# A bank plan and a loop order for the gated expert product of a recurrent block with mixture of experts

**Profiler page.** How to read it: one execution, slowest core, us unless ns; L and a number is a source line. 1 busy time by engine, 2 the same in 40 slices (tenths; PEclk the granted TensorE clock), 3 DMA queues, 4 the chain that set the end, 5 groups by cost and what they waited for, 6 DMA issues and landing times.

```text
span 6209.0 us, 51816 instructions; the slowest of 8 cores (6155.2 to 6209.0 us)
## 1 busy us (share of the span) xinstructions
PE 4213.3 (68%) x16304; PEld 1670.7 (27%) x16304; DVE 2435.4 (39%) x3968; ACT 1267.3 (20%) x1843; POOL 630.7 (10%) x1186
## 2 busy tenths in 40 slices
PE   5556556565656457787778777745778777877785
PEld 1122222121212123333333333312333333333331
DVE  2443333333333343434343434354343434434434
ACT  1233223131313211111111111121111111111112
POOL 1001011111111101011001110100101010101010
PEclk8778888787878678898988988866889888988897
DMA  5444444343435213233223322321223232323241
GB/s 75 67 64 73 66 66 75 52 77 51 78 43 80 31 28 52 39 62 51 48 45 61 51 50 43 61 51 21 48 44 62 51 55 38 67 44 55 38 68 38
DMA packets 179673, 336.62 MB, mean 54 GB/s; under 512 B 19424, under 2 KB 39920, under 8 KB 179280
## 3 DMA queue, kind: packets, MB, share of 16 engines
q0 software_dynamic: 175248, 324.92, 32.3%
q1 hardware_dynamic: 4160, 8.39, 0.4%
HBM read 649.41 MB, written 8.39 MB: 106 GB/s over the span
## 4 chain that ended last, share of the span: by engine, by line
PE 55%; DVE 18%; ACT 11%; DMA 8%; issue 5%; DVEq 1%; ACTq 0%; POOL 0%; POOLq 0%
PE pb L163 55%; DMA w2s<-w 3%; ACT bufA L853 3%; DMA wi<-wi_xh 2%; DVE bufB L868 2%; DVE bufA L858 2%; ACT bufC L882 2%; DMA wi<-wi_gate 2%; DVE sa L486 1%; DVE bufA L877 1%; DVE sa L468 1%; ACT L464 1%; ACT ssf L464 1%; ACT L520 1%; DVE ssqbf L362 1%
## 5 line engine op out<-in xcount | busy, mean ns | idle before, releaser
L163 PE MATMUL pb<-xn,wq 128*128 128x512 bf16 x9216 | 2279.9, 411 | 555.7 <-ACT bufA L853 555.7
L163 PEld LDWEIGHTS pb<-xn,wq 128*128 128x128 bf16 x9216 | 950.6, 104 | 1890.5 <-issue 995.1
L163 PE MATMUL pb<-sxh,wg 128*128 128x512 bf16 x2304 | 594.6, 422 | 360.7 <-ACT ssf L520 342.2
L163 PE MATMUL pb<-a_s,w2s 128*128 128x512 bf16 x2304 | 554.3, 399 | 298.4 <-DVE a_s L908 232.5
L858 DVE SCALAR_TENSOR_TENSOR bufA<-pb,c_b3g,bufA 128x512 f32<-128x512 f32 x256 | 192.2, 751 | 1191.2 <-ACT bufA L853 1168.8
L853 ACT ACTIVATE bufA<-pb,c_b1g 128x512 f32<-128x512 f32 x256 | 175.9, 687 | 2016.5 <-PE pb L163 2004.1
L163 PE MATMUL pb<-sxnbf,wi 128*128 128x512 bf16 x1152 | 329.6, 430 | 241.1 <-DMA wi<-wi_xh 96.3
L163 PEld LDWEIGHTS pb<-sxh,wg 128*128 128x128 bf16 x2304 | 238.2, 106 | 716.9 <-issue 518.1
L163 PEld LDWEIGHTS pb<-a_s,w2s 128*128 128x128 bf16 x2304 | 225.6, 101 | 619.2 <-issue 398.8
L882 ACT ACTIVATE bufC<-bufA 128x512 f32<-128x512 f32 x288 | 181.2, 629 | 784.4 <-DVE bufA L877 784.4
L887 DVE TENSOR_TENSOR bufA<-bufA,bufC 128x512 f32<-128x512 f32 x288 | 199.3, 692 | 242.4 <-ACT bufC L882 242.4
(11 more groups left out here) (145 smaller groups left out, 2965.3 us busy)
## 6 DMA issues: line engine op xcount, KB each, us to landing
wg<-wgates POOLq DMA_DIRECT2D x192, 384.0 KB, 5.3
wq<-w1g POOLq DMA_DIRECT2D x128, 256.0 KB, 3.7
wq<-w3g POOLq DMA_DIRECT2D x128, 256.0 KB, 4.6
wq<-w1l POOLq DMA_DIRECT2D x128, 256.0 KB, 5.8
wq<-w3l POOLq DMA_DIRECT2D x128, 256.0 KB, 6.6
w2s<-w POOLq DMA_DIRECT2D x128, 256.0 KB, 3.7
wi<-wi_xh POOLq DMA_DIRECT2D x96, 256.0 KB, 3.9
wi<-wi_gate POOLq DMA_DIRECT2D x48, 256.0 KB, 3.7
```

What stands on the lines that cost most here:

```text
L163: t.matmul(o, l, r, start=s1, stop=s2),
```

**Starting point.**

| | before |
|---|---|
| time, median of 2 runs | 6525.85 us (6471.72 and 6579.98) |
| the profiled execution's own time | 6210.49 us |
| its span | 6209.0 us (cores 6155.2 to 6209.0) |
| PE, matmuls | 4213.3 us busy, 68% |
| DVE | 2435.4 us, 39% |
| ACT | 1267.3 us, 20% |
| PE granted clock, mean of the slowest core | 0.835 of full |
| the chain that ended last | PE 55%, DVE 18%, ACT 11%, DMA 8% |

**Reference program.**

```python
x = x + _layernorm(_L0_attn_ref(_layernorm(x), ...))
x = x + _layernorm(_L0_ffn_ref(_layernorm(x), ...))

def swiglu(h):
    g = jnp.minimum(h[..., ::2], LIMIT)
    l = jnp.clip(h[..., 1::2], -LIMIT, LIMIT)
    return g * jax.nn.sigmoid(ALPHA * g) * (l + 1.0)

h1 = jnp.einsum('td,efd->etf', xt, w1) + b1[:, None, :]
h3 = jnp.einsum('td,efd->etf', xt, w3) + b3[:, None, :]
a = swiglu(h1 * h3)
y = jnp.einsum('etf,edf->etd', a, w2) + b2[:, None, :]
routed = jnp.einsum('te,etd->td', cw, y)
sh = swiglu((xt @ sw1.T + sb1) * (xt @ sw3.T + sb3))
shared = sh @ sw2.T + sb2
return (routed + shared).reshape(inp_shape)
```

**Patch.** In the experts the two halves no longer take turns within a weight tile: half 0 does its 32 matmuls in banks 0 to 3, then half 1 its 32 in the same banks, each followed by its own evictions. The routing weights stay in banks 6 and 7, where VectorE reads them, and are no longer copied to `cwb_sb`. The second product uses banks 4 and 5, one for each half, where it had 0, 1, 4 and 5, and its weights have three buffers where they had two. `lngate`, the layer norm's statistics, takes the banks to use as an argument: 2 and 3 after the recurrence, 0 and 1 after the experts, 4 to 7 elsewhere as before.

```diff
-        def lngate(srcs, sqs, ten_after, tag, src_waits=None, sq_waits=None):
+        def lngate(srcs, sqs, ten_after, tag, src_waits=None, sq_waits=None,
+                   banks=(4, 5, 6, 7)):
+            sb0, sb1, bb0, bb1 = banks
             n = len(srcs)
             for c in range(n):
                 w = list(src_waits[c]) if src_waits else ([ten_after] if c == 0 else [])
-                t_mm(pb[4][0:1, :], c_onec[:], srcs[c],
+                t_mm(pb[sb0][0:1, :], c_onec[:], srcs[c],
                      start=(c == 0), stop=(c == n - 1),
-                     waits=(bank_wait(4) if c == 0 else []) + w,
+                     waits=(bank_wait(sb0) if c == 0 else []) + w,
...
-                                    ("v", S.n["v"]), f"ln1_{st}")
+                                    ("v", S.n["v"]), f"ln1_{st}", banks=(2, 3, 2, 3))
...
                 w2s = WStream([fsb(f"w2s{j}", [128, E, 128], BF16)
-                               for j in range(2)], "w2s", "w2")
+                               for j in range(3)], "w2s", "w2")
                 c_sel8 = fsb("c_sel8", [8, E, 128], F32)
-                cwb_sb = fsb("cwb_sb", [128, 2, ST], F32)
...
-                            tcw = S.n["t"]
-                            cwg = [guard["cwb_sb"]] if "cwb_sb" in guard else []
-                            for t in range(2):
-                                v_op(lambda v, t=t: v.tensor_copy(
-                                        out=cwb_sb[:, t, :], in_=pb[6 + t][:, :]),
-                                     waits=[("t", tcw)] + (cwg if t == 0 else []),
-                                     tag=f"cwbc{p}{e}")
-                            bank_guard[6] = ("v", S.n["v"])
-                            bank_guard[7] = ("v", S.n["v"])
-                            cwb_v = ("v", S.n["v"])
                         cwb_t = S.n["t"]
                         for m in range(E):
                             ql = []
@@ -831,49 +822,46 @@
                                         if not shared else
                                         [d_sw1g, d_sw3g, d_sw1l, d_sw3l][q_][m])
                                 ql.append(wq[q_].load(srcs))
-                            for q_ in range(4):
-                                for k in range(NC_D):
-                                    for t in range(2):
-                                        t_mm(pb[q_ + 4 * t][:, :],
-                                             wq[q_].slot(ql[q_])[:, k, :],
-                                             xn2[:, k, t * ST:(t + 1) * ST],
-                                             start=(k == 0), stop=(k == NC_D - 1),
-                                             force_inc=(k == NC_D - 1),
-                                             waits=(bank_wait(q_ + 4 * t) if k == 0 else [])
-                                                   + ([wq[q_].wait(ql[q_])] if (k == 0 and t == 0) else [])
-                                                   + ([xn2_v[(t, k)]] if (e == 0 and m == 0 and q_ == 0) else []),
-                                             tag=f"q{q_}{p}{e}{m}{t}")
                             for t in range(2):
                                 tloc = slice(t * ST, (t + 1) * ST)
                                 pp = (m * 2 + t) % 2
+                                for q_ in range(4):
+                                    for k in range(NC_D):
+                                        t_mm(pb[q_][:, :], wq[q_].slot(ql[q_])[:, k, :],
+                                             xn2[:, k, tloc],
+                                             start=(k == 0), stop=(k == NC_D - 1),
+                                             waits=(bank_wait(q_)
+                                                    + ([wq[q_].wait(ql[q_])] if k == 0 else [])
+                                                    + ([xn2_v[(t, k)]] if (e == 0 and m == 0 and q_ == 0) else [])
+                                                    + ([("t", cwb_t)] if (k == 0 and q_ == 0 and t == 0) else [])),
+                                             tag=f"q{q_}{p}{e}{m}{t}")
                                 tc = S.n["t"]
                                 bias = lambda cb, sb2_: (
                                     sb2_[:, m:m + 1] if shared else cb[:, e, m:m + 1])
-                                bt = 4 * t
-                                a_op(lambda a, pp=pp, bt=bt, b_=bias(c_b1g, c_sb1g): a.activation(
-                                        out=bufA[:, pp, :], in_=pb[bt][:, :],
+                                a_op(lambda a, pp=pp, b_=bias(c_b1g, c_sb1g): a.activation(
+                                        out=bufA[:, pp, :], in_=pb[0][:, :],
                                         func=AF.Identity, bias=b_, scale=1.0),
                                      waits=[("t", tc)], tag=f"t1{p}{e}{m}{t}")
                                 a1 = S.n["a"]
-                                v_op(lambda v, pp=pp, bt=bt, b_=bias(c_b3g, c_sb3g): v.scalar_tensor_tensor(
-                                        out=bufA[:, pp, :], in0=pb[bt + 1][:, :],
+                                v_op(lambda v, pp=pp, b_=bias(c_b3g, c_sb3g): v.scalar_tensor_tensor(
+                                        out=bufA[:, pp, :], in0=pb[1][:, :],
                                         scalar=b_, in1=bufA[:, pp, :],
                                         op0=OP.add, op1=OP.mult),
                                      waits=[("t", tc), ("a", a1)], tag=f"gg{p}{e}{m}{t}")
-                                a_op(lambda a, pp=pp, bt=bt, b_=bias(c_b1l, c_sb1l): a.activation(
-                                        out=bufB[:, pp, :], in_=pb[bt + 2][:, :],
+                                a_op(lambda a, pp=pp, b_=bias(c_b1l, c_sb1l): a.activation(
+                                        out=bufB[:, pp, :], in_=pb[2][:, :],
                                         func=AF.Identity, bias=b_, scale=1.0),
                                      waits=[("t", tc)], tag=f"t2{p}{e}{m}{t}")
                                 a2 = S.n["a"]
-                                v_op(lambda v, pp=pp, bt=bt, b_=bias(c_b3l, c_sb3l): v.scalar_tensor_tensor(
-                                        out=bufB[:, pp, :], in0=pb[bt + 3][:, :],
+                                v_op(lambda v, pp=pp, b_=bias(c_b3l, c_sb3l): v.scalar_tensor_tensor(
+                                        out=bufB[:, pp, :], in0=pb[3][:, :],
                                         scalar=b_, in1=bufB[:, pp, :],
                                         op0=OP.add, op1=OP.mult),
                                      waits=[("a", a2)], tag=f"ll{p}{e}{m}{t}")
-                                bank_guard[bt] = ("a", a1)
-                                bank_guard[bt + 1] = ("v", S.n["v"] - 1)
-                                bank_guard[bt + 2] = ("a", a2)
-                                bank_guard[bt + 3] = ("v", S.n["v"])
+                                bank_guard[0] = ("a", a1)
+                                bank_guard[1] = ("v", S.n["v"] - 1)
+                                bank_guard[2] = ("a", a2)
+                                bank_guard[3] = ("v", S.n["v"])
...
-                                            scalar=1.0, in1=cwb_sb[:, t, :],
+                                            scalar=1.0, in1=pb[6 + t][:, :],
...
-                            guard["cwb_sb"] = as_done
+                            bank_guard[6] = as_done
+                            bank_guard[7] = as_done
                         for m2 in range(E):
                             li = w2s.load(d_w2[e, m2] if not shared else d_sw2[m2])
                             for t in range(2):
                                 tloc = slice(t * ST, (t + 1) * ST)
-                                b = 4 * t + (m2 % 2)
+                                b = 4 + t
...
-                                    sq_waits=[q3_v[c] for c in range(NC_D)])
+                                    sq_waits=[q3_v[c] for c in range(NC_D)],
+                                    banks=(0, 1, 0, 1))
```

More of the change, by code:

```diff
@@ L255, in lngate @@
                 w = list(sq_waits[c]) if sq_waits else []
-                t_mm(pb[5][0:1, :], c_onec[:], sqs[c],
+                t_mm(pb[sb1][0:1, :], c_onec[:], sqs[c],
                      start=(c == 0), stop=(c == n - 1),
-                     waits=(bank_wait(5) if c == 0 else []) + w,
+                     waits=(bank_wait(sb1) if c == 0 else []) + w,
                      tag=f"{tag}sq")
@@ L261, in lngate @@
             inv = 1.0 / (128 * n)
-            v_op(lambda v: v.tensor_scalar(out=row_m[:], in0=pb[4][0:1, :],
+            v_op(lambda v: v.tensor_scalar(out=row_m[:], in0=pb[sb0][0:1, :],
                                            scalar1=inv, scalar2=None, op0=OP.mult),
                  waits=[("t", tcnt)], tag=f"{tag}m")
-            v_op(lambda v: v.tensor_scalar(out=row_q[:], in0=pb[5][0:1, :],
+            v_op(lambda v: v.tensor_scalar(out=row_q[:], in0=pb[sb1][0:1, :],
```

(26 more changed lines are left out.)

**Predicted.** TensorE was taken to be bound by what frees its banks. Savings of 479, 116 and 45 us sum to 640: 6210 to 5570 us, factor 0.897; on the timed 6526 us, 5850 us, range 5560 to 6080 us.

**Effect.** New time over old: 0.8862, so faster.

The changed kernel takes 0.8862 of the time of the kernel before (95% interval 0.8835 to 0.8889), so its time is 11.4% less. The medians of all runs are 5760.78 us (5513.88 to 6083.48, 11 runs) and 6355.94 us (6206.78 to 6710.71, 10 runs). These medians hold executions in which the cores of a die ran at a lower clock; the ratio and all that follows leave them out, and go by executions of 5514 to 5522 us after and 6207 to 6248 us before. The forecast was 5850 us (5560 to 6080). It was the factor 0.897 times the timed 6526 us, which is itself above those 6207 to 6248 us; the 5514 to 5522 us after the change lie just under the range. So the factor is the figure to compare: 0.897 forecast, 0.8862 measured.

The account below looks back on a forecast made before the run.

Parts of the forecast that it names:

- the whole vector chain: Before each expert chunk: TensorE's 3.33 us stop for the second half's eviction, said to stand behind the first half's vector work.
- First product: Experts' first matmuls: each expert falls from 155.3 to 128.7 us as halves run one after the other; 479 us saved.
- The clock, 1.7 us for each long stop: After the 3.33 us stop, 63 matmuls take 15.44 us, 64 unstopped 13.98 us: granted clock starts low, costing 1.7 us.
- The way to no gain: Each of 270 short stops also drops the clock: at 1.7 us about 6340 us, at 2.4 near 6500; within 2%: 0.04.
- Wait for the activations ahead of the second product: Second product waits for one chain, not two: about half of 12.92 us goes, 18 x 6.4 = 116 us saved.
- Third buffer: Third w2 buffer removes second-product waits of 0.81 and 1.69 us, 18 x 2.5 = 45 us saved.
- a short stop of 1.04 us twice a chunk: First product after the change: only the 1.04 us stop for ScalarE's first eviction remains, 15 in each expert.
- The dropped copies and the bank moves in the norms are worth little either way: Routing-weight copies and norm banks: little gain or loss expected, no size given.

**Why the prediction was right, and where its terms were off.**

**The cause.** The kernel became faster because the two halves of 512 tokens no longer take turns within a weight tile: each half's matmuls are finished early enough for ScalarE and VectorE to work it off behind the other half's matmuls. With this reordering alone, on the old banks, copies and buffers, the kernel took 5279 to 5285 us, against 6212 us before and 5514 to 5522 us with the whole change. TensorE's idle time ahead of the first product fell from 555.7 us to between 0 and 10.6 us with it.

**The figure forecast.** The factor was forecast as 0.897 and measured as 0.8862; for the profiled execution that is 5570 us against 5521 us. The 5850 us (5560 to 6080) were this factor times a timed 6526 us, from executions of 6472 and 6580 us, while the ratio was measured from executions of 6207 to 6248 us before and 5514 to 5522 us after. These last lie about 40 us under the forecast's range; the median of all, 5761 us, lies in it. So the closeness in microseconds is in part the luck of that scaling, and the terms below are what can be judged.

**What bounds it before: right in substance, loose in one point.** The forecast said that TensorE stood still for 1.04 and 3.33 us in each chunk, waiting for evictions, and that the second stood behind "the whole vector chain" of half 0. It stood behind ScalarE's sigmoid of half 0, which waits for only three vector instructions; the whole chain is behind the 12.92 us wait before the second product. Whether the stop shortens when ScalarE's list has half 1's eviction ahead of that sigmoid was not tried.

**First product, 479 us forecast, 531 us measured.** Idle time fell from 555.7 to 264.5 us and busy time from 2279.9 to 2039.9 us. The mechanism was right and the size was off. The forecast took one chunk, of 20.19 us, for all, and 155.3 us for an expert; the mean expert took (2279.9 + 555.7) / 18 = 157.5 us, which is 40 us over the kernel: 20.19 us was a chunk on the short side, and others of the same trace have 15.9 to 16.4 us in the place of its 15.44. After the change an expert took 128.0 us where 128.7 us had been reckoned, mainly since every other short stop is 0.93 us and not 1.04 us: 12 us more.

**The clock, 1.7 us for each long stop: right.** 240 us in 126 long stops are 1.9 us each. That it was the clock was shown by adding work: with 13 more matmuls in each long stop, 63 matmuls took 13.76 us, where they had taken 15.44 us, and the kernel fell from 6212 to 5976 us. Over 3 us from 0.4 us behind the end of a long stop the granted clock was 0.53. The Trainium skill, "TensorE: Matmul & The Clock Gate", section "HAM oscillation — how this bites in real kernels", tells that waits for data between groups of matmuls let the clock fall, and each group then starts at the low one. The trace agrees for the stop of 3.33 us.

**The way to no gain did not come.** The forecast feared that each short stop would lower the clock as well. Behind stops of 0.93 to 1.04 us all 32 matmuls took 7.07 us, and over 121 us with 15 such stops the granted clock was 1.00; in whole 400 us stretches of the experts it was 0.96 to 0.98, against 0.88 to 0.90 before. The Trainium skill, "TensorE: Matmul & The Clock Gate", section "A second HAM failure mode: psum-queue depth-cycling", says that small stops between groups of matmuls, as banks are cycled, can make the clock swing between its two levels. Here they did not, and the measurement decides.

**Wait for the activations ahead of the second product, 116 us forecast, 109 us measured:** 232.5 us fell to 123.8 us, since only one half's chain is left behind the last matmul. The stop is still about 7 us and still starts the second product at the low clock, which is why that product's busy time (554.3 and 550.9 us) did not fall.

**Third buffer, 45 us forecast, about 66 to 77 us measured.** The forecast added up only the first two waits of a second product and left out the later, shorter ones. The trace before has 65.6 us of waits for these loads, the trace after none; with two buffers put back into the changed kernel they were 77.1 us, and it took 5596 us, not 5521.

**What the forecast did not ask: what the shared banks cost.** It reckoned with a short stop of 1.04 us twice a chunk, and that stop came. But it took the stop as given. It is there because both halves share banks 0 to 3, and each must wait until the other's bank 0 is evicted. In four banks the stops are 264.5 us; with the order alone, in eight banks, they are gone (0.0 us on a core with a complete record), though TensorE does the same matmuls in the same order. Core against core, that kernel's first product is 309 us shorter than the changed one's (1995.8 against 2304.4 us), its second product 76 us longer for want of the third buffer, and all else 14 us shorter: 5273 against 5519 us. The reordering in eight banks with the third buffer was not run.

**"The dropped copies and the bank moves in the norms are worth little either way": as far as was tried, right.** After the experts the statistics matmuls of the second half now wait for the first half's output chain, which still reads their bank: the idle time ahead of them rose from 96.6 to 121.9 us, and that ahead of the broadcast fell from 219.9 to 208.0 us, in all 13 of the 19 us that came back. The dropped copies of the routing weights were not tried alone; the kernel with the order alone still has them, and its first product has no idle time, so there they delay it by nothing.

**The sum.** 640 us were forecast and 690 us measured in the profiled executions (6209.0 to 5519.3 us). The 50 us between them are, by the rows: 52 more in the first product, 21 more by the third buffer and 3 more in the second product's busy time, 7 less in the activation wait, and 19 that came back elsewhere.

**What to carry to other kernels.**

Where two tiles share a weight load, finish one tile's accumulation before the next one's, if each matmul loads its weights anyway (before and after, the profile counts 16304 weight loads for 16304 matmuls): then the first tile is worked off behind the second. Give each tile banks of its own, since the same order in half the banks brings the wait for the first eviction back once a tile. And look for slow matmuls behind a stop before summing only idle time: here the stops cost 4.4 us a chunk in idle time and 1.9 us more in clock.

**What had not been expected of the hardware.**

The largest surprise is that work put into a stop shortened the kernel before: 126 x 13 = 1638 more matmuls, about 358 us of work at 13.98 / 64 us each, made it about 235 us shorter, since the bank that TensorE waited for came free at the same time either way, and the granted clock of the expert stretches went from 0.88 to 0.90 up to 0.95 to 0.97.

In the stretches read, stops of up to 1.7 us within the second product and of 1.0 us in the first left the clock high, stops of 3.3, 7 and 13 us were followed by slow matmuls. Stops of about 2.0 to 2.7 us, waits for the second product's weights, went either way: with the order alone, a stop of 2.44 us was followed by 31 matmuls in 8.56 us, while on another core 32 took 7.07 us behind one of 2.71 us. In the kernel before, 32 took 8.75 us behind 2.17 us, and 7.07 us behind 1.97 us. What decides between the two stays open.

Without any stop, for 110.68 us on end, the granted clock was 1.00. What is missing in the 400 us stretches of that kernel (0.96 to 0.98) lies at the starts of the second products: 0.57 over 5 us behind a stop of 6.89 us.
